# Attention units written out straight in place of loops on the engines

### What is the reference?

```python
x = x + layernorm(attn0(layernorm(x)))      # 32 query heads, 8 key/value heads
x = x + layernorm(ffn_lora(layernorm(x)))
x = x + layernorm(attn1(layernorm(x)))      # 32 query heads, 32 key/value heads
x = x + layernorm(ffn_gptq(layernorm(x)))

# each attn, after projections and rotary:
scores = einsum(q, k) / sqrt(16)            # 1024 x 1024 per head
attn = softmax(where(causal, scores, -inf))
out = einsum(attn, v) @ Wo
```

### Which lines change?

On each of the five engines `Fori`, a loop that the engine runs with a register as its count, becomes a Python `range`. The body is then written four times into the program. The unit's number becomes a constant, so that counts in waits and places in tiles are constants too. The order of the operations on each engine is the same, and so are their sizes, buffers and semaphores.

```diff
@@ sync
-            with sp.Fori(0, (UNITS - 4) // SETS) as three:
+            for three in range((UNITS - 4) // SETS):
                 for i in range(SETS):
                     load(three * SETS + SETS + i, i)
                     shift(three * SETS + 2 + i, (2 + i) % SETS)
@@ gpsimd
-            with pool.Fori(0, (UNITS - 4) // SETS) as three:
+            for three in range((UNITS - 4) // SETS):
                 for i in range(SETS):
                     mask(three * SETS + 1 + i, (1 + i) * NS)
                     stage(three * SETS + SETS + i, i)
@@ tensor
-            with pe.Fori(0, (UNITS - 4) // SETS) as three:
+            for three in range((UNITS - 4) // SETS):
                 for c in range(2, SETS + 2):
                     period(three * SETS + c, NORMAL, NORMAL, start_of(c), c, three)
@@ scalar
-            with act.Fori(0, (UNITS - 4) // SETS) as three:
+            for three in range((UNITS - 4) // SETS):
                 for c in range(2, SETS + 2):
                     act_unit(three * SETS + c, NORMAL, start_of(c), c)
@@ vector
-            with dve.Fori(0, (UNITS - 4) // SETS) as three:
+            for three in range((UNITS - 4) // SETS):
                 for c in range(2, SETS + 2):
                     dve_unit(three * SETS + c, NORMAL, start_of(c))
```

### What did one profiled run look like?

How to read it: one execution, slowest core, us unless ns; L and a number is a source line. 1 busy time by engine, 2 the same in 40 slices (tenths; PEclk the granted TensorE clock), 3 DMA queues, 4 the chain that set the end, 5 groups by cost and what they waited for, 6 DMA issues and landing times. The chain is left out here.

```text
span 2099.5 us, 31347 instructions
## 1 busy us (share of the span) xinstructions
PE 1811.6 (86%) x9072; PEld 819.9 (39%) x9072; DVE 1263.5 (60%) x3604; ACT 816.1 (39%) x1022; POOL 471.8 (22%) x847
## 2 busy tenths in 40 slices
PE   6958888888889897999688888888884999999998
PEld 3533333333334454444333333333342444444443
DVE  5588888787844554546788788878388321011111
ACT  2106666565674343110166565656732111111000
POOL 3312212211221212423022222212256320000000
PEclk9968999998999898999699999989997999999999
DMA  8441331331300000247024433433052210000000
GB/s 293 139 91 25 49 49 25 47 48 26 47 3 0 1 0 21 90 121 186 16 40 58 63 53 43 62 55 41 13 156 77 72 35 15 1 20 0 20 0 20
DMA packets 57848, 111.15 MB, mean 53 GB/s; under 512 B 19687, under 2 KB 20727, under 8 KB 57224
## 3 DMA queue, kind: packets, MB, share of 16 engines
q1 hardware_dynamic: 54104, 98.81, 22.9%
q0 software_dynamic: 2048, 9.51, 1.5%
q10 hardware_dynamic: 1584, 1.57, 0.2%
HBM read 77.36 MB, written 32.51 MB: 52 GB/s over the span
## 5 line engine op out<-in xcount | busy, mean ns | idle before, releaser
L802 ACT ACTIVATE att_probs<-banks 128x1024 f32<-128x1024 f32 x576 | 573.3, 1025 | 421.7 <-PE banks L707 420.5
L845 DVE CUSTOM_DVE_ANT_0 banks<-banks,mask_q 128x128 f32<-128x128 f32 (+3 forms) x1024 | 468.6, 527 | 29.8 <-PE banks L696 21.0
L696 PE MATMUL banks<-att_k_stack,att_q_stack 48*128 48x512 f32 (+3 forms) x1536 | 291.8, 419 | 105.8 <-ACT att_probs L802 65.2
L654 POOL TENSOR_SCALAR_AFFINE_SELECT att_probs<-att_probs 128x256 f32<-128x256 f32 x512 | 198.9, 406 | 789.4 <-ACT att_probs L802 782.3
L842 DVE TENSOR_REDUCE att_chunk_max<-banks 128x2 f32<-128x1024 f32 x256 | 312.2, 1225 | 85.1 <-PE banks L696 61.9
L707 PE MATMUL banks<-att_q_stack,att_k_stack 50*128 50x512 f32 (+3 forms) x1536 | 294.6, 427 | 74.0 <-DVE att_chunk_max L845 53.3
L729 PE MATMUL banks<-att_probs,att_v_unit 128*17 128x512 f32 (+3 forms) x3072 | 318.2, 511 | 6.4 <-POOL att_probs L654 2.6
L1456 PE MATMUL banks<-ffn_xT,w_gate_up 128*128 128x512 f32 (+1 forms) x704 | 305.8, 597 | 0.7 <-ACT ffn_xT L226 0.7
L707 PEld LDWEIGHTS banks<-att_q_stack,att_k_stack 50*128 50x128 f32 x1536 | 135.7, 196 | 351.7 <-DVE att_chunk_max L845 174.5
L696 PEld LDWEIGHTS banks<-att_k_stack,att_q_stack 48*128 48x128 f32 x1536 | 149.5, 203 | 193.5 <-ACT att_probs L802 108.1
L1456 PEld LDWEIGHTS banks<-ffn_xT,w_gate_up 128*128 128x128 f32 (+1 forms) x704 | 133.0, 189 | 172.4 <-issue 171.3
(11 more groups left out here) (119 smaller groups left out, 1415.1 us busy)
## 6 DMA issues: line engine op xcount, KB each, us to landing
att_q_stack<-q_parts SPq DMA_DIRECT2D x192, 128.0 KB, 4.5
q_parts<-proj_parts SPq DMA_DIRECT2D x32, 512.0 KB, 3.4
att_k_stack<-k_parts SPq DMA_DIRECT2D x96, 128.0 KB, 6.0
k_parts<-proj_parts SPq DMA_DIRECT2D x20, 512.0 KB, 2.8
att_k_stack<-k_parts SPq DMA_DIRECT2D x96, 64.0 KB, 4.1
gate_up_room<-in_qweight_gu SPq DMA_DIRECT2D x8, 688.0 KB, 5.4
x<-in_x SPq DMA_DIRECT2D x4, 1024.0 KB, 12.4
out<-x SPq DMA_DIRECT2D x16, 256.0 KB, 2.0
```

Of the source, the lines that this page charges most:

```text
L654: pool.affine_select(out=block, in_=block, compare_op=ALU.is_ge, fill=0.0, base=0, pattern=[[0, 2], [1, P]], channel_multiplier=-1).then_i ...
L696: mm = nc.tensor.matmul(banks[:, e, at:at + b - a], q_stack[slot][rows, p, qt * P:(qt + 1) * P], k_stack[slot][rows, p % KP, a:b], start=T ...
L802: nc.scalar.activation(probs[(c * NS + s) % PROB_SETS][p][:, :, :], ring[(begin + pos) % RING][:, :, :], ACT.Exp, scale=1 / HD ** 0.5).the ...
L845: r = nc.vector.tensor_tensor_reduce(out=banks[:, e, at:at + b - a], in0=banks[:, e, at:at + b - a], in1=k.mask_q[:, 512 - b + a:], scale= ...
```

### How long did it take before?

| | value |
|---|---|
| median of 3 runs | 2100.39 us |
| profiled execution | 2101.3 us, its span 2099.5 us |
| mean granted clock of TensorE | 0.941 |
| TensorE matmuls busy | 1811.6 us (86%) |
| VectorE busy | 1263.5 us (60%) |
| ScalarE busy | 816.1 us (39%) |
| GpSimd busy | 471.8 us (22%) |

### Faster or slower?

Change in run time: -2.3%.

The kernel with straight attention took 2050.53 us (median of 4 runs, 2048.84 to 2054.65 us), against 2100.42 us before: ratio 0.9766, 95% interval 0.9749 to 0.9783, 49.9 us less. The prediction had 2064.5 us and a range of 2056 to 2078 us.

A forecast was written before the change was run, and what follows sets the result against it. Attention was taken as bound by a tight ring of TensorE, VectorE and ScalarE, where late VectorE or TensorE instructions are not hidden. 2100.4 - 33.8 (jumps) - 2 (registers) gave about 2064.5 us, range 2056 to 2078 us.

The forecast's parts named there:

- The term for the jumps: Loop ends in attention: removing three jumps back per layer was to save 16.9 us per layer, 33.8 us in both.
- How that term was divided: Each jump back in the attention loop: 3.3 us of its own, with the slower clock after the pause adding the rest.
- the ring: Attention loop body: TensorE, VectorE and ScalarE work tightly over three pairs of banks; VectorE busy 26.12 of 29.19 us.
- the register term: Loop registers (wait counts, places) in attention: removing them saves 9.7 us at most over 22 intervals, taken as 2 us.
- The bound: At the loop's exit: interval of 28.75 us, 0.44 us under one within, so 9.7 us at most over 22.
- The feared counter-effect: Longer straight code stalls engines once per unit: 774 us in place of 676 us, time 2198 us; chance of slower 0.04.

### Why was the prediction right in direction and too small in size?

**What the gain was, and its main cause.** The kernel went from 2100.4 to 2050.5 us; the prediction was 2064.5 us with 2056 us as its lower end, so it was wrong in size. The main cause is the end of the loop's jumps back on VectorE, each of which was followed by a pause and by a stretch of TensorE's clock at half speed. In the kernel before, the six units with a jump lasted 32.8 us longer in sum than ordinary units of the loop, and with straight code none of them is left. It is VectorE's jump that does it: with the loop put back on TensorE alone the kernel took 2050.3 us, with it on ScalarE alone no unit with a jump was longer than its neighbours, and with it on VectorE alone the pauses and the long units were back. That last kernel took 2097.1 us, but this is no measure of the jumps alone, since it also had slow stretches in units without a jump, which the kernel before did not have. The second cause is the end of ScalarE's register steps: with the loop put back on ScalarE alone the kernel took 2068.5 us, with each unit at 29.06 us in place of 28.46 us.

**The term for the jumps held.** The prediction put it at 33.8 us. By the operation that marks each unit, the six intervals with a jump lay 32.8 us above ordinary ones.

**How that term was divided was off.** The prediction gave 3.3 us of each jump to VectorE's pause and the rest, about 2.3 us, to the clock. The pause did not reach the unit's length in full: VectorE stood still for 3.0 to 3.8 us, but TensorE, which works ahead of it in the ring, waited only 1.55 to 2.35 us. The clock took more than its share. In a kernel with the loop on VectorE alone, a unit without any jump in which the clock was at 0.50 for 20 us took 35.30 us, 6.7 us over its neighbours. At that rate, an estimate, the 64 us at half clock in the six long units cost 21 of their 32.8 us, about 3.6 us per jump, and the pause 1.9 us. The division did not enter the sum, which had been read from whole units; that the sum held says nothing for it. The Trainium skill ("TensorE: Matmul & The Clock Gate", section "Part 1: The HAM clock gate") has it that a gate halves the array's clock according to how busy it has been of late. The traces agree in part: in the loops of the kernel before, the clock fell six times, each time right after TensorE had waited for VectorE behind a jump, and came back to 1.00 after 7 to 14 us; which of the shorter waits bring a fall they leave open.

**The step that failed is the size of the register term.** The prediction took 2 us for it, and 9.7 us as its most. It measured 0.73 us per unit, 16 us over the 22 intervals inside the loops. The bound came from an interval of 28.75 us at the loop's end that was read as straight code. The mark sits at the seventh of the 18 key entries of a unit, so about two thirds of that interval were still the loop's last unit; a wholly straight one takes 28.46 us. And within the bound the 2 us were a guess: no row of the trace before gave them. The steps that cost are those of ScalarE (0.60 of 0.73 us), which is idle for a third of the unit but hands back the banks that TensorE waits for; VectorE's cost 0.12 us and TensorE's nothing that can be seen. With 16 us in this term the same sum, 2100.4 - 33.8 - 16, gives 2050.6 us. That this meets the measured 2050.5 us so closely is in part luck: the four runs of the kernel after spread over 5.8 us, and the profiled executions have 52.1 us less in attention and 5.5 us more elsewhere.

**The feared counter-effect stayed away.** A program three times as long might have stalled in reading its own code. It reads more (67 packets of TensorE's code in place of 40), but every unit of straight code lasted 28.43 to 28.48 us. Reading ahead in straight code is hidden here, reading after a jump is not.

**What stays open.** Why the clock falls after some of the short waits and not after others. In straight code TensorE waited for VectorE up to 1.14 us and kept its clock through twelve units of each layer. With the loop on VectorE alone it waited 1.25 to 1.28 us in every unit, 24 times, and the clock fell after nine of them. With the loops on all engines and the stack loads moved behind the jump, it fell after waits of 0.75 and 0.52 us behind a jump and not after one of 0.41 us. With the loads moved and the loop on VectorE alone it did not fall after waits of 0.55, 0.69 and 0.76 us there. And how much of VectorE's pause is the DMA queue: with the stack loads moved it went from about 3.1 to 2.0 us in layer 0, but the moved loads disturbed layer 1, so that no whole-kernel time speaks for it. SyncE's and GpSimd's loops were never the only ones.

### What carries over to other kernels?

Price a loop on the engines by three things: the register steps on the engine that hands back buffers, even where it is mostly idle; whether its body is still held by the engine at the jump (TensorE's body of three units cost nothing; with six its matmuls stood still for 3.2 and 4.0 us after the jump); and whether the pause makes TensorE wait so that its clock falls, which here was about two thirds of the 5.5 us per jump. Fewer jumps over a larger body may gain nothing: with a body of six units, one jump per layer in place of three gave 4 us, and no jump gave 50 us. To read what a loop costs, take an interval that lies wholly in straight code, and compare the granted clock of long and short units before the pause gets the whole blame.

### What did the runs show of the hardware that was not expected?

- TensorE's code for three units was kept over the jumps of its loop: its instruction queue moved 40 packets of 16 KB in the whole run and none over three jumps. That for six units was read in again (76 packets, 12 of them in the one second pass looked at), and the wait of the next weight load behind the jump went from 0.85 to 4.1 us.
- VectorE's jump back read code each time: with the loop on VectorE alone, at least one packet of 8 KB started within 3 us after each of six jumps and none after the two loop ends. VectorE then stood still for 3 us and more while data was being moved, and for about 2 us where the data came later.
- With the loop on VectorE alone, a wait of TensorE of 1.25 us for VectorE was followed by 20 us at 0.50 of the clock, without any jump ahead of it in the unit; the same wait stood in 24 units, and the clock fell after nine. The kernel with two passes over a body of six had such a unit too (34.99 us).
- With the loops or VectorE's alone in place, the run times of the experiments spread more (the kernel before 2093.0 to 2115.7 us in 19 runs, VectorE's loop alone 2085.1 to 2115.7 us in 10) than without them (2048.6 to 2057.7 us in 4 with TensorE's loop alone). Slow stretches that come in some executions would explain it, and the mean clock goes along: with VectorE's loop alone it was 0.940 in the shortest run and 0.921 in the longest. Where the stretches lay was not traced run by run.
